# A fused early-fusion layer: the source-row load of a mixture step is issued ahead of the residual's store and load

### What is the reference?

```python
h = tokens(x); h = concatenate([h, txt], axis=1)
h = h + attn(layernorm(h))                 # kept in DRAM as h1_rows
h = h + ffn(layernorm(h))                  # the mixture stage and what follows
def ffn(src):
    xn = layer_norm(src)
    x2 = src + moa(xn)                     # top-2 attention experts
    return x2 + moe_ffn(layer_norm(x2))    # top-2 feed-forward experts
```

### What was edited?

SP issues the load of `hm` for pair n + 2 as the first transfer of step n. Before, it came third, behind the wait for pair n - 1's residual, that residual's store, and the load of `hr`. Its own wait is the same: ScalarE must have made `src` of pair n, which it does in step n - 2. No transfer and no arithmetic is added or taken away.

```diff
                 ahead2, ahead, now, late = stages(k)
+                if ahead2:
+                    if k is None or k >= 0:
+                        sp.wait_ge(src_ready, at(sp, n + 1))
+                    sp.dma_start(hm[:, par], h1_dram[bass.ds(n * PAIR + 2 * PAIR, PAIR), :].rearrange("(c p) d -> p c d", p=TT)).then_inc(hm_in[par], 16)
                 if late:
                     sp.wait_ge(resid_ready, at(sp, n * 1))
                     sp.dma_start(resid_dram[bass.ds(n * PAIR - PAIR, PAIR), :].rearrange("(c p) d -> p c d", p=TT), resid[:, :, :]).then_inc(stored, 16)
                 if now:
                     sp.dma_start(hr, h1_dram[bass.ds(n * PAIR, PAIR), :].rearrange("(c p) d -> p c d", p=TT)).then_inc(hr_in, 16)
-                if ahead2:
-                    if k is None or k >= 0:
-                        sp.wait_ge(src_ready, at(sp, n + 1))
-                    sp.dma_start(hm[:, par], h1_dram[bass.ds(n * PAIR + 2 * PAIR, PAIR), :].rearrange("(c p) d -> p c d", p=TT)).then_inc(hm_in[par], 16)
                 if ahead:
```

### What does the profiler show before the change?

One profiled execution on the slowest core, in us unless ns is written; L12 is line 12 of the kernel. 1 busy time (PEld: TensorE's weight loads), 2 busy tenths in 40 slices (PEclk: granted clock), 3 DMA queues, 4 the chain that ended last, 5 costly groups with the idle time before them and its releaser, 6 DMA issues.

```text
span 3458.3 us, 62176 instructions
## 1 busy us (share of the span) xinstructions
PE 2754.6 (80%) x20957; PEld 1884.8 (55%) x20957; DVE 2404.0 (70%) x6010; ACT 1648.5 (48%) x5709; POOL 762.7 (22%) x871
## 2 busy tenths in 40 slices
PE   3768888888888888858999999999999997588500
PEld 2435555555555555535666666666666665466400
DVE  3548878888878878836777777777777776555444
ACT  2336767666666666723333333333334332476400
POOL 0000000000000000012333333333333332466400
PEclk9869999999999999979999999999999998799855
DMA  7110000001000001024444445444444442455576
GB/s 195 35 31 23 27 25 25 25 27 34 27 25 25 25 26 35 18 85 131 146 151 150 148 145 153 145 150 148 137 150 151 146 145 86 137 173 171 168 232 216
DMA packets 251493, 353.57 MB, mean 102 GB/s; under 512 B 34791, under 2 KB 218258, under 8 KB 246826
## 3 DMA queue, kind: packets, MB, share of 16 engines
q1 hardware_dynamic: 220970, 289.80, 28.0%
q0 software_dynamic: 27072, 57.96, 5.4%
q10 hardware_dynamic: 3136, 1.84, 0.2%
HBM read 193.42 MB, written 160.25 MB: 102 GB/s over the span
## 4 chain that ended last, share of the span: by engine, by line
DMA 19%; PE 13%; DVE 11%; issue 6%; POOL 3%; SPq 2%; ACT 1%; DVEq 0%; POOLq 0%
PE wide L1845 7%; DMA arena<-h_rows 6%; DMA arena<-token_rows 3%; DMA expert_queries<-arena 3%; DMA token_rows<-arena 2%; DMA arena<-expert_queries,qidx 2%; POOL arena L770 2%; DMA arena<-routed_rows 2%; PE wide L1881 2%; DVE arena L1427 1%; DVE arena L1425 1%; DVE arena L1424 1%; DVE stA L1439 1%; DVE st L1475 1%; DVE resid L1484 1%
## 5 line engine op out<-in xcount | busy, mean ns | idle before, releaser
L867 ACT ACTIVATE arena<-arena 128x165 f32<-128x165 f32 x1536 | 646.0, 424 | 226.5 <-DVE arena L1232 226.5
L1226 DVE TENSOR_TENSOR arena<-wide,decay 128x990 f32<-128x990 f32 x256 | 302.5, 1182 | 182.1 <-PE wide L1696 181.1
L1845 PE MATMUL wide<-ow,arena 128*110 128x256 f32 x1536 | 350.4, 386 | 7.4 <-DVE arena L1427 6.0
L1845 PEld LDWEIGHTS wide<-ow,arena 128*110 128x110 f32 x1536 | 267.8, 178 | 78.4 <-DVE arena L1427 17.2
L720 POOL COPY arena<-arena 128x192 f32<-128x192 f32 x128 | 40.8, 348 | 1182.2 <-DVE arena L1248 1182.2
L1232 DVE TENSOR_REDUCE arena<-arena 128x6 f32<-128x990 f32 x256 | 299.9, 1172 | 0.1
L867 ACT ACTIVATION_READ_ACCUMULATOR arena<-arena 128x1 f32 x1536 | 290.7, 189 | 0.0
L1852 PE MATMUL bank_p<-qw,arena 128*110 128x512 f32 x384 | 196.9, 637 | 62.7 <-DVE arena L1326 62.7
L770 POOL DMA_INDIRECT arena<-expert_queries,qidx x192 | 201.3, 1049 | 191.4 <-DMA expert_queries<-arena 143.3
L1243 DVE COPY arena<-bank_h 128x384 f32<-128x384 f32 (+1 forms) x384 | 209.3, 545 | 1.8 <-PE bank_h L1716 0.9
L747 POOL DMA_INDIRECT routed_rows<-xnf,rows_u x192 | 192.2, 1001 | 61.9 <-issue 56.2
(11 more groups left out here) (259 smaller groups left out, 6173.8 us busy)
## 6 DMA issues: line engine op xcount, KB each, us to landing
expert_queries<-arena SPq DMA_DIRECT2D x96, 440.0 KB
masks<-onehot_rows SPq DMA_DIRECT2D x32, 1320.0 KB, 8.1
rel_span<-arena SPq DMA_DIRECT2D x64, 493.5 KB, 4.0
arena<-routed_rows SPq DMA_DIRECT2D x180, 128.5 KB, 2.3
arena<-h_rows SPq DMA_DIRECT2D x64, 330.0 KB
arena<-token_rows SPq DMA_DIRECT2D x64, 330.0 KB
h_rows<-arena SPq DMA_DIRECT2D x32, 330.0 KB
arena<-rel_span SPq DMA_DIRECT2D x128, 82.5 KB
```

Source lines behind the costliest of these rows:

```text
L867: last = nc.scalar.activation(row, row, ACT.Exp, bias=lmax[:, place, 3 * (j % 2) + s:3 * (j % 2) + s + 1], scale=1.0, accum_out=sums[:, s, ...
L1226: nc.vector.tensor_tensor(lsc[:, place].rearrange("p s (h k) -> p h s k", h=2), both, same, ALU.mult).then_inc(ls_taken, 1)
L1845: i = mm(ACC[j // 2][0:TT, (j % 2) * D:(j % 2 + 1) * D], lhs(j), rhs, start=seq_start and j != 1, stop=last_, skip_group_check=True)
```

### How fast was the old version?

| what | value |
|---|---|
| median of 3 runs | 3451.23 us (3448.03 to 3464.27) |
| the profiled execution: its time, its span | 3460.05 us, 3458.3 us |
| busy: PE, DVE, ACT, POOL | 80%, 70%, 48%, 22% of the span |
| mixture stage, 1480 to 2880 us: PE, DVE, ACT, POOL busy | 1270.76, 983.28, 524.43, 483.02 us of 1400 |
| granted TensorE clock in that stretch, of full speed | 0.96 |
| DMA share in that stretch | 0.47 |
| masks load (1320 KB), median from issue to landing | 8.1 us |

### What was predicted before the run?

The prediction took VectorE's wait for hm in the mixture stage as paid in full: 30 steps x 1.59 = 48 us off, some 45 realised, bounded by TensorE's 55.1 us. It gave 3406 us, between 3391 and 3430 in 8 of 10 cases.

### Did it help?

Slower: a run takes 0.87% more time than it did.

| | before | after |
|---|---|---|
| median of 6 runs | 3456.08 us (3448.03 to 3464.27) | 3488.02 us (3478.16 to 3494.30) |
| ratio to before, 95% interval | 1 | 1.0087 (1.0062 to 1.0113) |
| profiled execution: its time, its span | 3460.05 us, 3458.3 us | 3494.30 us, 3492.5 us |
| granted TensorE clock, 1580 to 2800 us | 0.98 | 0.94 |
| 31 mixture steps, sum of their lengths | 1324.77 us | 1358.16 us |

The kernel became 0.9% slower. A step's length is taken here from one start of GpSimd's root for the second normalisation (`rsB`, once in each step) to the next. The sums differ by 33.4 us and the spans by 34.2, so that all of the loss lies in the mixture stage. The last row of the table adds up windows of 0.5 us, of which (1 - granted clock) / 0.5 counts as time at half clock.

The account below looks back on a forecast made before the run.

Parts of the forecast that it names:

- The load lands before VectorE asks: Mixture stage: hm, issued about 1987.5, lands about 1996, some 4 us before DVE (VectorE) asks for it.
- The worst case reckoned for it: Mixture step: hm lands only after the masks' 8.1 us and 8 more, near 2003.6, no later than now.
- TensorE's stop ahead of the third queries shrinks: Mixture stage: TensorE's 55.1 us standstill, 1.97 per step, for queries DVE takes behind the statistics, gives room to follow.
- So nearly all of the wait comes off the step: Mixture stage: statistics' wait paid in full; 30 steps x 1.59 = 48 us off, some 45 us realised.
- something that a few steps would meet: Mixture stage: a few steps meet another wait, such as the queries' DRAM trip, so 45 us is taken, not 48.
- the forecast gain: Mixture stage: 1.59 us off each of 30 steps, 48 us, of which some 45 us realised.
- TensorE's idle time was counted as room: Mixture stage: TensorE's 55.1 us of standstill taken as room to follow and as upper bound of the gain.
- The way to the slower side: Mixture stage: hm lands as late as now behind 1320 KB of masks, scores start 0.5 us later, about 3466 us; slower 0.02.

### Why was the prediction wrong?

The prediction was 3406 us, 45 us less than the 3451.23 us then measured. The kernel took 32 us more, 3488.02 against 3456.08.

**Main cause.** In each step TensorE makes queries in three parts, VectorE adds a bias to them, SP stores them to DRAM, GpSimd fetches the rows of the chosen experts back with six gathers, and TensorE turns (transposes) what was gathered. Moving the load removed VectorE's wait, but it also moved TensorE's idle time from the third part of the queries to the gathered queries, almost unshortened, and behind the gathered queries TensorE's granted clock falls to its lower level, in a typical step for some 6.8 us. A step that took 41.68 us at full clock took 44.24 us. When the gap there was filled with 1.95 us of useless matmuls, the clock stayed at 1.00 in most steps, the typical step came back to 41.7 us, and the kernel took 3431.92 us.

Point by point:

- *The load lands before VectorE asks.* Right. The wait of the statistics for these rows, 44.5 us in all between 1580 and 2800 us, was gone. (The worst case reckoned for it, a landing at 2003.6, was called no later than before. It would have been 0.7 us later, as the statistics began at 2002.87 in that step. Nothing came of it.)
- *TensorE's stop ahead of the third queries shrinks.* Right: from 55.1 to 8.3 us.
- *So nearly all of the wait comes off the step.* This is the step that failed. From VectorE's second query sum two paths lead to the turning of the gathered queries: TensorE's own work, and the trip of the queries through DRAM, which is store, six gathers by GpSimd, landing. In the kernel before, the trip was already the longer one, by 0.34 us in a step at full clock; 13.8 us of such waits over 22 steps stood in the list of waits. So a gain needed the trip, too, to move by as much as VectorE did. With VectorE 1.49 us earlier, TensorE's own work arrived 1.5 us earlier and the queries did not: they were turned 23.44 us into a step at full clock before, and 23.44 us into a typical step after. The prediction named this trip as something that a few steps would meet and took off 3 us for it; 27 of the first 29 steps met it, with a stop of 1.78 us or more. The 1.59 us per step that VectorE no longer lost came back as TensorE's wait for the queries, which went from 0.34 to 1.82 us.
- *Why the trip did not shorten.* Of the 1.49 us, 1.00 went between the issue of the second query store and the first gather (4.57 us before, 5.57 after), and 0.60 in the fifth gather (0.95 before, 1.55 after). VectorE's first masked product (attention outputs times the experts' masks), which had begun 0.19 us behind the start of this gather, had moved along with VectorE and now began 0.80 us ahead of it, and the gather ended 0.82 us behind the product, as it did in 22 of 29 steps wherever it had begun. In the two steps of the changed kernel in which the fifth gather still began before the product, TensorE hardly stopped (0.26 and 0.46 us) and the step took 40.12 and 40.62 us, 1.6 and 1.1 us less than the 41.68 us of before: the forecast gain is there when the queries come. No run moved the product, so this rests on the times in the traces. The residual's store and load are not the reason for the first part: with both moved behind the query stores the kernel still took 3483.96 us and the first gather began 15.06 us into the step, against 15.17. What else held that store up was not tried.
- *TensorE's idle time was counted as room, without a price for where it lies.* The stops at the two places sum to 2.09 us both in a step at full clock before and in a typical step after, and to 68.9 us before and 63.7 after between 1580 and 2800 us, so that by idle time alone the change should have come out about even. The loss is the clock: 0.98 before and 0.94 after in that stretch, and 54.6 us at half clock before against 163.8 after in the first 29 steps. That the late statistics had kept the gap in a cheaper place is shown by a run with the new order of transfers in which VectorE was held up for about 1.7 us by repeated statistics: it took 3448.37 us, 40 us less than without the delay.
- *The way to the slower side* was said to be the 1320 KB of masks delaying the rows and the bias loads, with 3466 us. It did not happen: the rows came in time, and that same run with the early load and the delay was not slower than the kernel before (ratio 0.9962, interval 0.9945 to 0.9979).

That the filling helped because it filled this gap, and not because more matmuls help in general, is shown by the kernel before with the same extra matmuls: its gap lies elsewhere, and it went from 3458.0 to 3488.18 us.

A fall of the clock behind the third part of the queries is cheaper. In the run with the delayed statistics, whose gap there is 1.89 us on average, the clock fell there in 10 of the first 29 steps, for some 3.4 us, and the step then took some 42.9 instead of 41.7 us. What stays open is why the clock falls behind a gap of 1.8 us at the gathered queries in nearly every step and mostly for 6.8 us, and behind an equal gap at the third queries in about a third of them and for 3.4 us.

### What carries over to other kernels?

Before counting a removed wait as gain, follow both paths from the waiting instruction to the place where they meet again, and look for a small wait at the meeting point: if the other path already ends last there, even by 0.3 us, the gain comes only as far as that path moves along. So go through its links one by one, and ask of each whether it moves, and what it will newly overlap with when other work has moved and it has not. On TensorE idle time has a second price, the clock behind it, and it depends on where the gap lies; compare the granted clock in the stretch behind each gap, not only the gaps' sum. If a gap can't be removed, work that the kernel has to do anyway may be better placed in it than ahead of it; here only matmuls of no use were tried.

### What did the runs show of the hardware?

- Behind a stop of 1.82 us TensorE's granted clock went from 1.00 to 0.50, and it fell about 1 us after the engine had begun to work again. Twelve matmuls at 0.50 took 2.79 instead of 1.74 us, and six that the fall ran through 2.27 instead of 1.54. The length of the stop does not decide it alone: in a step of the changed kernel that began at 1831.12 a stop of 1.83 us at the same place was followed by 1.00 throughout. The Trainium skill, "TensorE: Matmul & The Clock Gate", Part 1: The HAM clock gate, says that the array's clock has two settings, half and full, and that recent activity releases it. The trace agrees as to the levels: windows wholly within such a stretch show 0.50, and those wholly outside it 1.00.
- GpSimd's gathers became longer as VectorE became earlier, and it is the moment of their start that counts. Between 1580 and 2800 us every gather that began more than 0.04 us after the start of one of VectorE's masked products (L1424 to L1427), and before its end, ended 0.80 to 0.84 us behind the product's end and took 1.13 to 2.29 us (28 of 174 gathers before, 58 of 168 after). All others took 0.94 to 1.05 us, also those during which a product began: in a step of the kernel before, the fifth began 0.19 us ahead of the product and took 0.95 us. The Trainium skill, "SBUF — State Buffer", SBUF: two separate sides, says that VectorE and GpSimd share a pair of ports under an exclusive lock: of a VectorE instruction with two inputs in SBUF and a GpSimd instruction that reads SBUF, the one that starts first holds the ports to its end and the other is blocked. The trace agrees for a gather that starts second, as the products have two such inputs. It differs for a product that starts second: that took 1.53 us beside a running gather as it did alone. In the kernel before, two gathers that began 0.03 and 0.04 us behind a product took 0.94 us, and there the product took 1.59 and 1.61. That these products take the lock was not tested.
